# Four groups of output rows stored by GpSimd's indirect DMAs in place of SyncE's plain stores

**Trace summary.** One profiled execution on the slowest core, in us unless ns is written; L12 is line 12 of the kernel. 1 busy time (PEld: TensorE's weight loads), 2 busy tenths in 40 slices (PEclk: granted clock), 3 DMA queues, 4 the chain that ended last, 5 costly groups with the idle time before them and its releaser, 6 DMA issues. The chain is left out here.

```text
span 1544.0 us, 28374 instructions
## 1 busy us (share of the span) xinstructions
PE 1438.5 (93%) x7836; PEld 1189.0 (77%) x7836; DVE 1129.5 (73%) x3201; ACT 901.5 (58%) x1773; POOL 752.7 (49%) x802
## 2 busy tenths in 40 slices
PE   4999999999999999998999999999998999999998
PEld 3888888886777777766888778788876777777776
DVE  5677777777777777876786676767776777777775
ACT  3555555566666666675555455455435666666665
POOL 1220000025666666754544544545565666666665
PEclk9999999999999999999999999999999999999999
DMA  5000000012331331231101101101102233233232
GB/s 164 13 1 0 0 0 0 0 37 82 103 110 60 104 110 60 105 110 56 56 2 56 56 1 55 55 1 56 56 1 97 83 118 112 80 116 113 79 117 76
DMA packets 42267, 96.49 MB, mean 62 GB/s; under 512 B 4499, under 2 KB 24394, under 8 KB 41162
## 3 DMA queue, kind: packets, MB, share of 16 engines
q1 hardware_dynamic: 37964, 92.95, 17.3%
q10 hardware_dynamic: 4222, 2.60, 0.6%
HBM read 90.68 MB, written 4.85 MB: 62 GB/s over the span
## 5 line engine op out<-in xcount | busy, mean ns | idle before, releaser
L384 POOL TENSOR_TENSOR kl<-AF,kh 128x512 fp32r<-128x512 f32 x288 | 370.7, 1288 | 230.5 <-ACT kh L676 230.5
L1523 DVE SCALAR_TENSOR_TENSOR PS<-PS,b1n,AF 128x512 f32<-128x512 f32 x256 | 193.9, 758 | 114.5 <-ACT AF L667 110.7
L288 PE MATMUL PS<-AR,w1h 128*128 128x512 f32 x576 | 234.8, 408 | 18.6 <-DVE AF L1538 17.1
L667 ACT ACTIVATE AF<-PS,b1n 128x512 f32<-128x512 f32 x288 | 197.2, 685 | 90.8 <-PE PS L290 90.7
L290 PE MATMUL PS<-AR,w1l 128*128 128x512 f32 x576 | 227.5, 395 | 0.0
L289 PE MATMUL PS<-AR,w1h 128*128 128x512 f32 x576 | 227.0, 394 | 0.0
L676 ACT ACTIVATE kh<-AF 128x512 fp32r<-128x512 f32 x288 | 181.3, 629 | 58.9 <-PE PS L290 46.1
L1538 DVE TENSOR_TENSOR AF<-PS,AF 128x512 f32<-128x512 f32 x256 | 176.9, 691 | 10.8
L288 PEld LDWEIGHTS PS<-AR,w1h 128*128 128x128 f32 x576 | 108.2, 188 | 69.0 <-DVE AF L1538 43.5
L1212 PE MATMUL PS<-wt,AF 128*128 128x256 f32 x512 | 132.5, 405 | 0.0
L290 PEld LDWEIGHTS PS<-AR,w1l 128*128 128x128 f32 x576 | 108.4, 188 | 25.6
(11 more groups left out here) (273 smaller groups left out, 3132.6 us busy)
## 6 DMA issues: line engine op xcount, KB each, us to landing
AF<-cw_rows SPq DMA_DIRECT2D x128, 512.0 KB, 5.4
AF<-decay_rows SPq DMA_DIRECT2D x8, 2048.0 KB, 7.1
X<-in_L_attn_a_Q_dram SPq DMA_DIRECT2D x8, 512.0 KB, 4.1
out_dram<-X SPq DMA_DIRECT2D x16, 256.0 KB, 2.3
AF<-in_L_ffn_rw_dram ACTq DMA_DIRECT2D x1, 1024.0 KB
AF<-in_L_ffn_rw_dram ACTq DMA_DIRECT2D x1, 512.0 KB
cw_rows<-cwT SPq DMA_DIRECT2D x32, 16.0 KB
AF<-in_L_attn_b_W_in_dram ACTq DMA_DIRECT2D x1, 384.0 KB
```

The lines of the kernel that those rows point to most:

```text
L288: pe.matmul(dst, ah, bh, start=start, stop=False)
L384: pool.tensor_tensor(gl[:, o, :], gw[:, p % 3, :], fp(gh[:, o, :]), ALU.subtract).then_inc(s["f_lo"], 1)
L667: act.activation(sil[:, o, :], PS[:, 2 * o, :], ACT.Silu, bias=b1[:, ORD[p], 0:1]).then_inc(s["f_s"], 1)
L1523: m = dve.scalar_tensor_tensor(gw[:, 0, :] if p == 0 else h, h, b1[:, ORD[p], 1:2], sil[:, o, :], ALU.add, ALU.mult)
```

**Timings so far.**

| what | before |
|---|---|
| measured time, median of 2 runs | 1545.01 us (1543.59 to 1546.44) |
| profiled execution: its time, its span | 1545.83 us, 1544.0 us |
| granted TensorE clock, mean share of full speed | 0.988 |
| TensorE matmul busy | 1438.5 us (93%) |
| VectorE, ScalarE busy | 1129.5 us (73%), 901.5 us (58%) |
| GpSimd busy | 752.7 us (49%) |
| stores of the output | 16 by SyncE, 256 KB each, 2.3 us from issue to landing |
| from 1500 to 1520 us: TensorE, GpSimd busy | 20.0 us, 12.81 us of 20 |

**Reference program.**

```python
x = L0_attn_a_Q
x = x + _L0_attn_a_ref(_layernorm(x), ...)     # attention on rotated rows
x = x + _L0_ffn_ref(_layernorm(x), ...)        # first feed-forward
x = x + _L0_attn_b_ref(_layernorm(x), ...)     # convolution and scan over the sequence
x = x + _L0_ffn_ref(_layernorm(x), ...)        # second feed-forward
return x

def _L0_ffn_ref(x, ...):
    shared_out = swiglu(x @ sw1 + sb1) @ sw2 + sb2            # 1 shared expert
    probs = softmax(x @ gate_w + gate_b)                      # 8 experts
    cw = the two largest probs of each row, 0 for the others
    out_e = swiglu(x @ rw1[e] + rb1[e]) @ rw2[e] + rb2[e]     # for every expert e
    return shared_out + sum over e of cw[:, e] * out_e
```

**Modification.** Groups 0, 13, 14 and 15 of the second feed-forward are no longer stored by SyncE. GpSimd makes a list of row numbers for each of their 16 tiles with four iota instructions ahead of the first feed-forward, and stores each tile by an indirect DMA: 128 rows of 512 bytes, one row number per partition. The four DMAs of group 0 stand in group 1, those of 13 in group 14 and of 14 in group 15, each behind the low part of `p == 3`; those of group 15 come last. SyncE keeps the other 12 groups, and at the end waits for both kinds. Nothing that is computed differs.

```diff
+        rows_at = sb("rows_at", [P, G4 * 4], mybir.dt.int32)
+        STORED = (0, NT // 4 - 3, NT // 4 - 2, NT // 4 - 1)
...
+        o_rows = out.rearrange("b s d -> (b s) d")
...
                 if g > 0:
-                    store(g - 1)
-            store(NG - 1)
-            sp_.wait_ge(s["o_done"], 16 * NG)
+                    if g - 1 not in STORED:
+                        store(g - 1)
+            sp_.wait_ge(s["o_done"], 16 * (NG - 4))
+            sp_.wait_ge(s["o_rows"], 16 * 4 * G4)
...
+            def store_rows(j):
+                g = STORED[j]
+                pool.wait_ge(s["su_at"], 4)
+                pool.wait_ge(s["f_x"], NG + g + 1)
+                for t in range(G4):
+                    pool.indirect_dma_start(o_rows, bass.IndirectOffsetOnAxis(ap=rows_at[:, j * G4 + t:j * G4 + t + 1], axis=0),
+                                            X[:, g * G4 + t, :], None).then_inc(s["o_rows"], 16)
+
-            def e_group(g, par, n_after, beside=None):
+            def e_group(g, par, n_after, beside=None, leaving=None):
                 for p in range(NX):
                     if p + 1 < NX or n_after > 0:
                         e_low(g, p, par)
+                    if p == 3 and leaving is not None:
+                        store_rows(leaving)
...
-                e_group(g0 + 1, 1, 2)
+                e_group(g0 + 1, 1, 2, leaving=0 if k == 1 else None)
...
-                    e_group(g0 + NG - 2, 0, 1)
-                    e_group(g0 + NG - 1, 1, 0)
-
+                    e_group(g0 + NG - 2, 0, 1, leaving=1)
+                    e_group(g0 + NG - 1, 1, 0, leaving=2)
+                    store_rows(3)
+
+            for j, g in enumerate(STORED):
+                pool.iota(rows_at[:, j * G4:(j + 1) * G4], [[P, G4]], base=g * GT, channel_multiplier=1).then_inc(s["su_at"], 1)
             experts(0)
```

More of the change, by code:

```diff
@@ L232, in hybrid_block_kernel @@
         names += """f_bn f_ag f_ve f_rs f_nm f_xn f_tr f_xh f_xf f_xl f_gl f_lg f_th f_cw f_ct f_ctc
-            f_h f_s f_g f_w f_hi f_lo f_o f_yc f_yb f_x f_wr f_c3""".split()
+            f_h f_s f_g f_w f_hi f_lo f_o f_yc f_yb f_x f_wr f_c3 su_at o_rows""".split()
         for k in (0, 1):
```

**Outcome.** The edit cost 1.2% of the run time.

The kernel with the change takes 1563.99 us (median of 2 runs, 1562.75 to 1565.24) against 1545.01 us before: 1.0123 times the time, 95% interval 1.0070 to 1.0176. It is slower by 19.0 us in the medians, less than 2% but clear of the interval.

The account below looks back on a forecast made before the run. Bound by TensorE in the second feed-forward and, at the very end, by the chain of last VectorE add, store, landing; 3 + 2.2 + 2.8 + 4.4 = 12.4 us slower, so 1557 us, between 1548 and 1570.

Parts of the forecast that it names:

- nothing is won on SyncE: Second feed-forward: nothing waits for the sixteen SyncE stores except the last, so nobody misses the four taken off; no gain counted.
- the price of an issue: GpSimd's time per indirect DMA: 1.2 us each, estimated between 0.39 and 1.29 us, so 4.8 us per group of four.
- the three stalls: TensorE waiting for low parts held up by four issues: about 3 us mid-group, 2.2 last group but one, 2.8 last group.
- the end: After the last add: four GpSimd issues precede the last landing instead of one SyncE issue, 4.8 - 0.39 = 4.4 us.
- a full TensorE does not give a stall back: Second feed-forward: TensorE is busy throughout, so time lost in a stall is not recovered later; no size of its own.
- strongest way to the other side: GpSimd issues cost at most 0.39 us: 1.6 us per group vanish, tail grows about 1.2 us, time 1546 us; no chance given.

**Why the prediction was right, and where its steps missed.**

The main cause of the slowdown is GpSimd's time, taken in blocks at two kinds of places where something waits for it. Four indirect DMAs in a row hold GpSimd for 4.8 to 5.2 us. Three such blocks stand ahead of low parts that TensorE needs, and one stands between the last add and the end. With the same twelve mid-group DMAs taken apart, no two in a row ahead of a low part, and the last group stored by SyncE, the kernel took 1545.96 us, that of before within 0.2%. With the blocks kept and only the last group stored by SyncE it took 1557.32 us.

**Right: nothing is won on SyncE.** The forecast said that nobody misses the stores taken off it. With three groups' stores taken off SyncE and their indirect DMAs spread out the time was 1545.96 us, against a median of 1545.97 us for the kernel before.

**Right, a little low: the price of an issue.** The forecast took 1.2 us each, as an estimate between SyncE's 0.39 us and a GpSimd pass of 1.29 us; no row fixed its place between them, so that it came this close is partly luck. In a block they came 1.27 us apart, 0.96 us of work and 0.30 us between; the first of a block was 0.98 to 1.21 us long, with 0.15 to 0.18 us ahead of it in a group's middle. A single one between two low parts took 1.17 us. The Trainium skill, "DMA: Bandwidth & Descriptors", section "SWDGE vs HWDGE vs iDMA", says that for a DMA issued from GpSimd a processor of GpSimd computes the descriptors in software; the trace agrees in that it shows 0.96 us of GpSimd's own time for a DMA of 128 rows. What GpSimd does in that time it does not show.

**Mis-sized: the three stalls, 8.0 us forecast, 12.2 us found.** The forecast was 3, 2.2 and 2.8 us, a late low part less GpSimd's idle time and the slack until TensorE takes it; for the second and third it gave no row for the slack. The growths were 4.68, 4.00 and 3.50 us. Two terms make up the difference. With matmuls of no use put into TensorE's waits, so that its clock held, the growths were 3.56, 2.95 and 2.81 us, 9.3 in all. Of the 1.3 us over the forecast 0.8 is the block, 5.20, 5.03 and 4.95 us in place of 4.8, and 0.5 is slack, nearly all of it in the last group but one, where the forecast's 2.2 us left 0.6 of slack and the run 0.03. The rest, 2.9 us, is a term that the forecast did not have: TensorE's clock. In the kernel with the change, after waits of 2.92, 2.33 and 2.79 us, the granted clock read 0.51 to 0.60 of full speed, that is the level of 1.2 GHz for most of the window, and matmuls came 0.43 us apart in place of 0.23. Then it went back to 1.00. The Trainium skill, "TensorE: Matmul & The Clock Gate", Part 1, describes a gate that passes half of the pulses when the array has been little active; the trace agrees in the pace, 0.43 against 0.23 us. That idle time brings the fall on is shown by filling it, in one profiled execution of each kernel: with the same blocks the clock stayed at 1.00 at all three places, while at the first and third it fell in both kernels that had the blocks and no filling. Traffic is not the reason, as the DMA share behind the first two filled waits was 0.69 and 0.98. The length of a wait does not settle it alone: the same 2.33 us at the second place were once followed by no fall, and why stays open.

**Mis-sized a little: the end, 4.4 us forecast, 5.0 us found.** Three more issues at 1.27 us make 3.8. GpSimd started 0.78 us after the add where SyncE had started after 0.03, which makes 0.75. From the last issue's start to the end it is 3.13 us, 2.69 before, which makes 0.44. With the last group stored by SyncE the end was back at 3.47 us from the add's start, against 3.41 before the change.

**Right: a full TensorE does not give a stall back.** What group 1 lost was still there at group 14: the stretch between took 269.41 us, 269.52 before.

The sum was 12.4 us forecast, 16.9 us in the profiled execution (17.2 us at the four places, less 0.3 us in the rest) and 19.0 us in the medians, so 1564 us came 7 us above the likeliest value and inside the range of 1548 to 1570 us. The last 2 us lie within the scatter: another execution of the same kernel had a span 2.5 us longer at a mean clock of 0.981 in place of 0.984, and the kernel before itself ran from 1543.58 to 1551.84 us.

The forecast's strongest way to the other side, issues as cheap as SyncE's 0.39 us, did not come. Yet its mechanism was seen when the blocks were taken apart: pieces of 1.17 us that fit into the idle time and slack cost nothing that the whole time shows.

**What to carry to other kernels.**

GpSimd's half-empty profile (49% busy) says little; what counts is how long one piece of foreign work holds up the next operation that another engine needs. Put such work down in pieces that fit its idle gaps, here one issue of about 1.2 us between two low parts, and keep it out of the chain at the end, where SyncE needed 0.03 us to start and 0.39 us to issue. When pricing a stall of a busy TensorE, add its clock: here 0.7 to 1.1 us per wait of 2.3 to 2.9 us beside the wait itself, and once, behind 2.33 us, nothing.

**What the hardware showed that had not been expected.**

- One wait of the same length, 2.33 us at the same place of the program, was followed by matmuls at half pace in one run (clock 0.59) and at full pace in another (clock 1.00), 1.05 us apart. With GpSimd passes in place of the DMAs a wait of 1.66 us in group 1 left the clock at 1.00, and one of 1.79 us in group 15 was followed by a window at 0.72. With the blocks taken apart the clock fell at the very end behind waits of 0.95 and 0.57 us; in the kernel before, waits of 1.11 and 0.57 us at this place were followed by matmuls at full pace.
- GpSimd began an indirect DMA 0.78 us after the add that it waited for; SyncE began a plain one 0.03 us after it. Between two indirect DMAs of a block there were 0.30 us each time, though the program has no wait there; the profile puts 10 of the 12 gaps down to issue and 2 to a TensorE matmul that GpSimd does not wait for.
- The transfers themselves were quick: 64 KB by 128 row numbers landed 2.2 to 2.3 us after the issue at the end, as SyncE's 256 KB did in 2.3 us. In group 1, where the shares were being spread to all partitions at a DMA share of about 1.0, they took 4.8 to 5.8 us, and no engine's work waited for it.
